# Two-layer transformer block on one core: preparation cut finer, the router's vector steps placed in attention's first batches, and experts and second layer joined in one block

**Trace summary.** The page is one execution under the profiler, slowest core; times in us unless marked ns, Lnnn a source line. Parts: engine busy times, 40 slices in busy tenths (PEclk is TensorE's granted clock), DMA queues, the critical chain, the costliest instruction groups (busy, mean ns, idle before and its releaser), DMA issues. The chain is left out here.

```text
span 1159.2 us, 17326 instructions
## 1 busy us (share of the span) xinstructions
PE 957.0 (83%) x4773; PEld 538.5 (46%) x4773; DVE 860.3 (74%) x1402; ACT 705.0 (61%) x1277; POOL 661.7 (57%) x616
## 2 busy tenths in 40 slices
PE   0663799998999999999499899989248999999994
PEld 0442123333333333332277677767125767767773
DVE  5457778786888788787277777777148999999992
ACT  2455166675777677677477677766126677677752
POOL 6643143433344331113257777777448999999894
PEclk9877599999999999999799999999659999999996
DMA  9263030302122130300243444342051111010000
GB/s 303 54 138 82 25 70 16 75 27 62 34 51 57 35 64 1 55 2 2 89 131 109 132 138 138 111 122 67 27 66 19 23 28 24 10 19 10 10 6 14
DMA packets 78177, 70.84 MB, mean 61 GB/s; under 512 B 14329, under 2 KB 68860, under 8 KB 77244
## 3 DMA queue, kind: packets, MB, share of 16 engines
q1 hardware_dynamic: 62652, 54.97, 18.5%
q0 software_dynamic: 13440, 14.56, 5.7%
q10 hardware_dynamic: 2016, 0.50, 0.2%
HBM read 50.86 MB, written 24.96 MB: 65 GB/s over the span
## 5 line engine op out<-in xcount | busy, mean ns | idle before, releaser
L739 DVE TENSOR_REDUCE mx_a<-ps 128x1 f32<-128x512 f32 x512 | 324.1, 683 | 88.1 <-PE ps L816 87.6
L681 ACT ACTIVATE PR_a<-ps 128x512 f32<-128x512 f32 x512 | 272.4, 601 | 116.5 <-PE ps L836 109.8
L816 PE MATMUL ps<-KS,QZ 96*128 96x512 bf16 x512 | 205.3, 403 | 25.4 <-DMA KS<-kscr 12.8
L836 PE MATMUL ps<-QZ,KS 99*128 99x512 bf16 x512 | 196.7, 389 | 9.9 <-ACT PR_a L681 8.5
L156 POOL TENSOR_TENSOR mrow_a<-nm_a,unit_col 16x128 bf16<-16x128 f32 x32 | 12.4, 389 | 264.8 <-ACT nm_a L687 264.8
L1326 POOL TENSOR_TENSOR pv<-ex,qkv 128x2048 f32<-128x2048 f32 x32 | 150.6, 4707 | 11.6 <-ACT ex L1565 11.6
L848 PE MATMUL ps<-PR_a,VA 128*32 128x512 f32 x1024 | 140.4, 621 | 0.7 <-ACT PR_a L681 0.7
L816 PEld LDWEIGHTS ps<-KS,QZ 96*128 96x128 bf16 x512 | 50.6, 99 | 190.0 <-DVE mx_a L739 128.4
L979 POOL TENSOR_TENSOR w_lo_e<-raw_e,w_hi_e 128x512 fp32r<-128x512 f32 x69 | 89.2, 1307 | 62.4 <-ACT w_hi_e L1007 62.1
L1647 PE MATMUL ps<-prod,ident 128*128 128x256 f32 x512 | 114.2, 381 | 8.1 <-issue 7.6
L985 POOL DMA_INDIRECT ytok<-yt_e,dest_e x92 | 94.1, 1023 | 31.5 <-issue 23.5
(11 more groups left out here) (236 smaller groups left out, 1779.2 us busy)
## 6 DMA issues: line engine op xcount, KB each, us to landing
QZ<-qscr SPq DMA_DIRECT2D x96, 64.0 KB
xs<-in_blank SPq DMA_DIRECT2D x1, 6072.0 KB, 24.0
xt_e<-xs SPq DMA_DIRECT2D x23, 264.0 KB, 3.8
raw_e<-in_W1a SPq DMA_DIRECT2D x23, 256.0 KB, 2.8
raw_e<-in_W1b SPq DMA_DIRECT2D x23, 256.0 KB, 3.3
raw_e<-in_W SPq DMA_DIRECT2D x23, 256.0 KB, 3.6
x_tok<-ytok POOLq DMA_DIRECT2D x16, 256.0 KB, 5.1
qscr<-part_p SPq DMA_DIRECT2D x16, 192.0 KB, 2.8
```

The lines of the kernel that those rows point to most:

```text
L681: nc.scalar.activation(PR[:, u % 2, j, :], ps[:, pos % 3, :], ACT.Exp, scale=scale).then_inc(s_pr, 1)
L739: nc.vector.reduce_max(mx[:, g % 2, col:col + 1], ps[:, max_bank(g, u, i), :], AX.X).then_inc(s_mxr, 1)
L816: nc.tensor.matmul(ps[:, max_bank(g, u, i), :], q[:, qt * P:(qt + 1) * P], kk, start=True, stop=True).then_inc(s_mxp, 1)
L836: nc.tensor.matmul(ps[:, pos % 3, :], k[:, kt * P:(kt + 1) * P], q, start=True, stop=True).then_inc(s_sc, 1)
```

**Starting point.**

| | us |
|---|---|
| median of 3 runs (lowest to highest) | 1158.86 (1155.29 to 1160.38) |
| the profiled execution: its own time | 1160.93 |
| its span in the profile | 1159.2 |
| busy: PE, DVE, ACT, POOL | 957.0, 860.3, 705.0, 661.7 |
| `prep`: first token tiles there; first transposes on PE; last write of `kscr` issued | 4.37; 31.41; 102.20 |
| `prep`: GpSimd's two fills of whole frames (KS, QZ), one after the other | 10.95 to 24.73, 6.92 each |
| `prep`: GpSimd's scale chain of 4, 8 and 20 columns | 7.00 to 10.99, 26.21 to 30.49, 40.64 to 49.22 |
| `prep`: VectorE's router steps | 101.02 to 116.80 |
| `attention`: first product on PE; last projection on PE starts | 121.27; 562.2 |
| `layer1`: first weight load issued; first statistics on DVE | 837.20; 848.43 |
| mean granted TensorE clock, as a share of full speed | 0.929 |

**Computes.**

```python
x = L0_attn_x                                   # (8, 512, 128)
xn = _layernorm(x)                              # no scale, no shift
x = x + attention0(xn) + experts0(xn)           # 16 heads of 8; softmax(q k^T / sqrt(128)) over 512 keys
xn = _layernorm(x)
x = x + attention1(xn) + ffn1(xn)               # softmax over the 16 heads of one token; fp4 products

def experts0(x):                                # router: best 2 of 8 experts, hidden size 512
    xn = x * rsqrt(mean(x * x) + eps) * ln_w
    vals, idx = top_k(xn @ Wg + bg, 2)
    w = softmax(vals)
    return sum over the 2 experts of w_e * ((silu(xn @ W1a_e + b1a_e) * (xn @ W1b_e + b1b_e)) @ W2_e + b2_e)

def ffn1(x):                                    # every operand rounded in blocks of 16 to fp4 and back
    h = silu(fp4_linear(x, w_gate)) * fp4_linear(x, w_up)
    return fp4_linear(h, w_down)
```

**Change tried.** In `prep` the router's five constant loads are gone, so that fewer loads are waited for; x arrives under three semaphores instead of two and its statistics are taken in pieces; GpSimd fills the QZ frame first, fills only the six rows of KS that need ones, and works out the scales in four pieces; `xs` is blanked in eight pieces, one per batch; the first batch's q and k come back in three portions, at batches 1, 3 and 5. The router's steps on VectorE go to `attention`, one or two behind each unit of batches 0, 1 and 2 (35 units have one), with the count products on TensorE in unit 14 of batch 0 in the bank `MISC`. The scatters into `xs` start in batch 2. The waits for `Wo` and its bias go to where they are first used. `experts` and `layer1` share one block: the second layer's weights, frames and bias rows are made ready during the slots, and the first four token tiles get their `ytok` rows through one plain load and two additions on VectorE.

```diff
@@ load_qk: the halves can be named
-        def load_qk(eng, QZ, KS, s_qk, b, p, which):
+        def load_qk(eng, QZ, KS, s_qk, b, p, which, halves=(0, 1)):
...
@@ prep, sync
-                                         a["x"][c].rearrange("(i p) f -> p i f", p=P)).then_inc(s_x[min(c, 1)], 16)
+                                         a["x"][c].rearrange("(i p) f -> p i f", p=P)).then_inc(s_x[min((c + 1) // 2, 2)], 16)
...
                             if edge == 1:
                                 sp.wait_ge(s_scr[0], WRITES)
-                                sp.wait_ge(s_frame, 3)
-                                load_qk(sp, QZ, KS, s_qk, 0, 0, (0, 1))
-                        sp.dma_start(xs, a["blank"]).then_inc(s_cleared, 16)
-                        pipelined(sp, B, 2, 2, 0, step)
+                                load_qk(sp, QZ, KS, s_qk, 0, 0, (1,))
+                            if edge in (3, 5):
+                                sp.wait_ge(s_zero, 1)
+                                load_qk(sp, QZ, KS, s_qk, 0, 0, (0,), (edge // 2 - 1,))
+                            part_rows = span(c, NS * CH // B)
+                            sp.dma_start(xs[part_rows, :], a["blank"][part_rows, :]).then_inc(s_cleared, 16)
+                        pipelined(sp, B, 2, B, 0, step)
@@ prep, gpsimd
+                        nc.gpsimd.memset(QZ[:, 0, :, :, :].rearrange("p a s t -> p (a s t)").bitcast(FP32), 0.0).then_inc(s_zero, 1)
...
-                        nc.gpsimd.memset(KS[:, :, :, :], 1.0).then_inc(s_frame, 1)
-                        nc.gpsimd.memset(QZ[:, 0, :, :, :], 0.0).then_inc(s_frame, 1)
+                        pool.wait_ge(s_rms, 1)
+                        two_ones = 1.0 + 0x3F80 * 2.0 ** -23
+                        nc.gpsimd.memset(KS[2 * KROWS:2 * KROWS + MROWS, :, :, :].rearrange("p a s t -> p (a s t)").bitcast(FP32),
+                                         two_ones).then_inc(s_kones, 1)
+                        pool.wait_ge(s_kones, 1)
                         scales(2, slice(TT, 3 * TT))
                         def step(c, p, turn, edge):
                             if edge == 1:
-                                scales(3, slice(3 * TT, NT))
+                                scales(3, slice(3 * TT, 5 * TT))
+                            if edge == 3:
+                                scales(4, slice(5 * TT, NT))
@@ prep, vector: statistics of tiles 4-11, their variance, tiles 12-23, then the steps; tiles 24-31 and the
   variance of 12-31 in step 0; the router's steps are taken out
...
@@ attention, vector
+                        def route(b, u):
+                            if b == 0 and u < 12:
+                                choose(u)
+                            if b == 1:
+                                if u < 4:
+                                    row_weights(u)
+                                elif u < 13:
+                                    places(u - 4)
+                                else:
+                                    rows_of(0, u - 13)
+                            if b == 2:
+                                if u < 3:
+                                    rows_of(1, u)
+                                elif u < 7:
+                                    slots(u - 3)
...
                                         if i == 2:
                                             release(of, half)
+                                if edge in (0, 1, 2):
+                                    route(edge, u)
-                        pipelined(dve, B, 2, 1, 1, step)
+                        pipelined(dve, B, 2, 3, 1, step)
@@ attention, tensor and scalar
+                                if edge == 0 and u == 14:
+                                    count(misc("CT", 0, 0))
...
+                                if edge == 0 and u == 14:
+                                    router_exp()
+                                if edge == 0 and u == 15:
+                                    keep_counts()
@@ attention, gpsimd
-                        pool.wait_ge(s_w, 32)
                         values(0, 0, False)
...
+                                if b == 2 and g == 0:
+                                    pool.wait_ge(s_placed, 1)
                                 for _ in range(3):
-                                    if done < 2 * NT:
+                                    if b >= 2 and done < 2 * NT:
@@ experts and layer1 in one block, each engine's part of the one before its part of the other
+                for s in range(NS):
+                    load(s)
+                    if s == 1:
+                        first.load(sp)
+                    if s in (6, 8, 10):
+                        first.spread_bias(sp, s // 2 - 3)
+                for p in range(2):
+                    sp.wait_ge(s_ys[p], 16 * TT * ((NS + 1 - p) // 2))
...
+                sp.dma_start(first.y0[:, :, :, :], ytok[0:2 * T, :].rearrange("(i p k) f -> p i k f", p=P, k=2)).then_inc(s_y0, 16)
...
                         def moments(c):
-                            dve.wait_ge(s_xa[c % 2][1], 16 * (c // 2 + 1))
+                    if c == 0:
+                        dve.wait_ge(s_y0, 16)
+                        for k in range(2):
+                            if k == 1:
+                                dve.wait_ge(s_x0, 1)
+                            nc.vector.tensor_tensor(x_tok[:, 0:TT, :], x_tok[:, 0:TT, :], first.y0[:, :, k, :], ALU.add).then_inc(s_x0, 1)
+                        dve.wait_ge(s_x0, 2)
+                    else:
+                        dve.wait_ge(s_xa[c % 2][1], 16 * ((c + 1) // 2))
```

More of the change, by code:

```diff
@@ L163, in head_product @@
                                      k.rearrange("p (d g) -> p d g", g=H)[:, d0:d1, :].unsqueeze(2).to_broadcast([P, n, H, H]), ALU.mult)
-        def load_qk(eng, QZ, KS, s_qk, b, p, which):
+        def load_qk(eng, QZ, KS, s_qk, b, p, which, halves=(0, 1)):
             for n in which:
                 src = (qscr, kscr)[n][bass.ds(b, 1)].rearrange("b h r x t -> h (b r) (x t)")
-                for hp in range(2):
+                for hp in halves:
                     row = hp * KROWS
@@ L348, in variance, with norm @@
                                          tmp_a[:, at], tmp_b[:, at], done)
-                        def norm(c, p, first=False, late=False):
+                        def norm(c, p, first=False, second=False, late=False):
                             if not first:
@@ L367, in norm @@
                                 dve.wait_ge(s_rms, 1)
+                            if second:
+                                dve.wait_ge(s_rms, 2)
                             nc.vector.tensor_tensor(xfS[:, p, :, :], xnS[:, p, :, :],
@@ L378, in _ @@
                         norm(0, 0, first=True)
[L379 to L384, removed]
+                        dve.wait_ge(s_x[1], 16 * 2)
+                        for r in range(TT, 3 * TT):
+                            moments(r)
+                        dve.wait_ge(s_st, 3 * TT)
+                        variance(slice(TT, 3 * TT), s_var)
+                        dve.wait_ge(s_x[2], 16 * (B - 3))
+                        for r in range(3 * TT, 6 * TT):
+                            moments(r)
                         dve.wait_ge(s_w, 16 * len(loads))
-                        dve.wait_ge(s_rms, 2)
+                        dve.wait_ge(s_rstd, 2)
                         def step(c, p, turn, edge):
-                            if edge == 2 - 1:
-                                norm(c + 1, 1 - p, late=True)
+                            if edge == 2:
                                 dve.wait_ge(s_rms, 3)
-                            elif edge is None or edge < B - 1:
-                                norm(c + 1, 1 - p, late=edge is None or edge >= 1)
+                            if edge is None:
+                                dve.wait_ge(s_rms, 4)
+                            if edge is None or edge < B - 1:
+                                norm(c + 1, 1 - p, second=edge == 0, late=edge is None or edge >= 1)
                             dve.wait_ge(s_v, c + 1)
@@ L432, in _ @@
[L432 to L438, removed]
@@ L465, in _ @@
-                        step_(nc.vector.tensor_reduce(of_slot[:, :], cmp[:, :, :], AX.X, ALU.add))
-                        step_(nc.vector.tensor_scalar(of_slot[:, :], of_slot[:, :], E - 1.0, None, ALU.min))
-                        step_(nc.vector.tensor_copy(slot_expert[:, :], of_slot[:, :]))
-                        step_(nc.vector.tensor_scalar(slot_key[:, :], of_slot[:, :], -float(E), None, ALU.add))
+                            if edge == 0:
+                                for r in range(6 * TT, NT):
+                                    moments(r)
+                                dve.wait_ge(s_st, NT)
+                                variance(slice(3 * TT, NT), s_var)
@@ L470, in _ @@
+                        pipelined(dve, B, 2, 4, 2, step)
                     @block.tensor
@@ L501, in _, with attention @@
```

(92 more changed lines are left out.)

1584 lines of the change are left out of this document (804 added, 780 removed).

**Effect.** The kernel now needs 3.4% less time.

The changed kernel takes 1119.07 us (median of 4 runs, 1114.24 to 1120.68) against 1157.07 us (median of 4 runs, 1153.93 to 1160.38): a ratio of 0.966, 95% interval 0.963 to 0.970, or 38.0 us less. The forecast was 1122 us in a range of 1107 to 1138 us. The profiled execution took 1114.24 us, its span is 1112.4 us, so its trace is that of the fastest of the four runs.

The account below looks back on a forecast made before the run. The prediction took TensorE's idle time at three seams as what the change could win back: 1159 - 17 - 14 - 10 + 5 gave 1123 us, and it forecast 1122 us, range 1107 to 1138 us.

Parts of the forecast that it names:

- The preparation: Stage before attention: fewer loads, shorter fills, earlier and finer scales and less ScalarE waiting were together to save 17 us.
- a finer scale chain: In the preparation: finer scales take some 3 us from the 8.6 us chain at 40.6 us but put a later one in.
- ScalarE's 7.2 us wait: In the preparation: ScalarE's wait on a scratch write queued behind q and k loads, 7.2 us, should mostly go.
- The gap to attention: Last scratch write to attention's first product: without router and bias load, start at about 107 us, not 121.3; 14 us saved.
- The second layer's start: Last expert scatter to second layer's first statistics, 21.9 us: landing, one load and two additions remain; 10 us saved.
- The router inside attention: In attention: slack of some 20% absorbs most of the router's 15.8 us on VectorE; about 5 us given back.
- The way to the other side: In attention: TensorE runs dry behind each of 35 router steps, losing 1.5 us each, 52 us; 1170 us; slower, chance 0.03.

**Why the prediction was right.**

The measured 38 us (1157.1 to 1119.1 us) come from time in which TensorE stood still or waited at the start and between the stages: by the traces before and after, 18.3 us in the preparation up to the last scratch write, 9.1 us between that and attention's first product, and 14.7 us between the experts' last scatter and the second layer's first statistics, 42.1 us in all. Some 4 to 5 us by estimate go back into attention, where the router's steps now are. The forecast was 1122 us, from savings of 17, 14 and 10 us at these three places and 5 us given back. Its mechanism is what the traces show, but part of its closeness is luck: the gap before attention gave 4.9 us less than forecast and the second layer's start 4.7 us more, and the two misses cancel. With the old preparation put back the kernel took 1131.5 us, with experts and second layer apart 1130.5 us, with the router back in the preparation 1121.9 us, against 1119.1 us. These single undoings add up to 26.6 us, not to 38. In the traces two reasons show. None of them brings back the start at 31.4 us, since none waits again for all fourteen loads. And the parts share a wait: with the old preparation the last scratch write came 13.7 us later but attention's first product only 8.2 us later, and with the router back the gap between the two grew by only 5.5 us, to 15.4 us, although the gap is 4.4 us where neither the router nor a blanking piece stands in it.

**The preparation, 17 us forecast, 18.3 us measured.** It was said that fewer loads, shorter fills and an earlier scale chain bring the start from 31.4 to about 19 us, and that a finer scale chain and the end of ScalarE's 7.2 us wait give 5 us more. The batch that sets the pace, the second, had its transposes at 19.2 us, the first at 11.6 us. But the parts came out otherwise: the first scratch write is 15.6 us earlier (40.70 to 25.14 us), and from there to the last only 2.7 us are saved. The old preparation with nine loads instead of fourteen had its first write at 34.86 us, so that 5.8 us are the loads' and 9.7 us those of fills and order. By the trace of the kernel before, what made the fourteen loads late was that the last was issued 1.2 us behind the 6 MB blanking of `xs` and landed 0.7 us behind it, at 31.37 us; a nine-load kernel with the same blanking had all loads by 11.3 us, as they were issued before it. Fourteen loads with the blanking put later were not tried. The finer chain brought nothing between the first two batches: the writes stand 13.0 us apart before and after, because GpSimd now waits 3.93 us for VectorE's statistics, which were moved there. The 7.2 us wait of ScalarE for a scratch write is gone from the trace, but other waits take most of its place: those for GpSimd's difference of q grew from 7.8 to 9.2 us, those for VectorE's difference from 2.9 to 4.2 us and those for TensorE from 1.3 to 3.1 us. All its waits together went from 25.4 to 22.9 us, near the 2.7 us saved.

**The gap to attention, 14 us forecast, 9.1 us measured.** This term was mis-sized most. The router and the wait for the bias load fell away as was said; what was not read off the diff is that one of the eight pieces in which `xs` is now blanked follows each batch's writes, the last one too, and the stage's end waits for it. With the pieces issued in the first four batches the gap is 4.4 us instead of 10.0 us, which is 14.6 us less than the old 19.07 us, as much as was forecast.

**The second layer's start, 10 us forecast, 14.7 us measured.** Landing, one load and two additions were to take about 12 us and take 7.2 us: 2.25 us from the last scatter's issue to the load's, 3.5 us for the load, 1.4 us for the additions. Of the forecast 12 us, 5 us were for the load and 1.4 us for the additions, so that some 5.5 us had been left for the scatters' landing, which is too much, and 1.5 us too much for the load. Of the old gap, GpSimd stood still for 9.7 us at the block's end, and that wait is gone with the block's end. With the two stages apart again the whole gap returned, 22.0 us.

**The router inside attention, 5 us forecast back, 4 to 5 us by estimate.** VectorE was busy 41.8 of 51 us in a batch without it and 48.3 us with it. Doubling the steps cost 13.6 us by the medians for 19.3 us of work (12.0 us if each kernel is set against the kernel before that ran beside it): the slack was nearly used up, and the forecast was right to count some of it as lost, for a reason that the doubled steps show, VectorE at 49 of 51 us and TensorE with 244 products where it had 279.

The way to the other side, 1.5 us lost behind every router step, did not come: 35 units would have lost 52 us, and a doubled load lost 16 us in attention.

The two profiles first compared differ by 46.8 us, 8.8 us more than the medians. In them attention is 5.6 us shorter after the change, although it has more to do. A second profile of the unchanged kernel was 5.1 us shorter there than the first, so the 5.6 us are not the change's. Two things differ from one execution to the next. TensorE waits once in each batch for the next batch's keys, 12.8 us together in the first profile and 9.9 us in the second, and 9.9 us after the change. And behind some of these waits, of 1.5 to 3.1 us, its clock falls from 2.4 to 1.2 GHz for a few products: five times in the first profile (about 1.6 us each by estimate), twice in the second (about 3 us each) and never in the changed kernel's, though it has such waits of up to 2.44 us. With both taken off, attention is about 421 us in both profiles of the unchanged kernel and 426 us after the change. The Trainium skill, in "TensorE: Matmul & The Clock Gate", section "What's actually happening", says of the products at a kernel's start that the number at the lower clock varies from run to run of one kernel. The two traces of the unchanged kernel show the same in the middle of a stage: 21 score products in five stretches in one, 19 in two in the other.

**What to carry to other kernels.**

Between stages, look for the last transfer that the end waits for, and not only for the last computation: a write that nobody needs for a long time, issued last, cost 5.5 us here. At the start of a kernel, look at what is issued ahead of the last small load: here one of 11.5 KB landed behind a transfer of 6 MB, 23.4 us after its issue. Moving work into a stage with slack is cheap until the slack is gone and then costs most of its length (14 to 16 us for 19.3 us here), so compare the receiving engine's busy time per batch with the batch, not with the whole span. And where the clock can fall in a stage, take a second profile of the unchanged kernel before a difference inside that stage is explained, and count the waits as well as the slow products.

**What the runs showed of the hardware.**

A fill on GpSimd costs by the number of elements in each partition, not by their bytes or by the number of partitions: 4,096 f32 elements in each took 3.51 us on 128 partitions and 3.51 us on 3, and the same bytes as 8,192 bf16 elements took 6.92 us.

A small VectorE operation can wait out such a fill. Timeline of VectorE before:

```profile
21.31 0.21 DVE L74 TENSOR_TENSOR small_p<-stats_p 128x28 f32<-128x28 f32 x1
21.55 3.22 DVE L75 TENSOR_SCALAR small_p<-small_p 128x28 f32<-128x28 f32 x1
24.81 0.21 DVE L76 TENSOR_TENSOR small_p<-stats_p 128x28 f32<-128x28 f32 x1
```

The operation in the middle ends at 24.77 us, GpSimd's fill at 24.73 us; its neighbours took 0.21 us. After the change it is 0.99 us, ending at 14.27 us behind the shorter fill's end at 14.25 us. The Trainium skill, in "SBUF — State Buffer", section "Who interferes with whom", says that VectorE's `tensor_scalar` can take the port pair that it shares with GpSimd and then waits for the other's whole instruction; the trace agrees in both kernels.

The end of a block after the experts took far longer than that of the preparation: from last issue to the next block's first instruction 10.6 to 10.7 us (with the two stages apart) against 4.4 us (with the blanking pieces issued in the first four batches). What makes the difference was not tried.
